# A two-layer decoder on eight cores: row-tiled scores, values in halves, first loads and weight rests in another order

## Chip, cores and metric

One Trainium2 chip, eight NeuronCores. Each core computes one row of the batch with the same program, and nothing is exchanged. The time is that of the slowest core, in microseconds.

## What is computed

x is 100 x 256 on each core, the context 361 x 192. Six blocks are added to x in turn, each on a layer norm of x:

```python
x = x + attn0(ln(x))            # 16 heads of 16, no mask, no output projection
x = x + cross0(ln(x), ctx) @ Wo # 16 heads, 361 keys, masked
x = x + moe0(ln(x))             # shared 512 + 16 experts of 64, 4 chosen in 2 of 4 groups
x = x + attn1(ln(x)) @ Wo + bo  # 16 heads, causal, biases
x = x + cross1(ln(x), ctx)      # one head of 256, biases
x = x + moe1(ln(x))             # 8 experts of 704, 2 chosen
```

All of it is to fp32 precision. The feed forwards compute every expert and weigh the hidden values by the routing.

## The kernel before

The five engines have their queues written out by hand, and counting semaphores order them. TensorE's queue is strictly in the order of the program.

*Layer norm n.* VectorE takes the moments (L657 to L661) and centres x, POOL raises the variance to -1/2 (`inverse_deviation(n)`, L346), VectorE scales to xn (L671), TensorE transposes its two halves (L1009), ScalarE and VectorE evacuate one each (L447, L681).

*Self attention s (0 and 1).* TensorE makes four projections, keys and queries of each half of the heads (`turned_product`, L1019), of two fp32 products each. ScalarE evacuates the queries to qT. The keys are staged as kst: for each head a copy of the 128 rows in which the rows of other heads are zero, by the factor hmask; VectorE stages heads 0 to 7 (L706, L708), POOL heads 8 to 15 (L357) from k1, a copy that ScalarE makes. `scores(g)` is one product of 128 rows with 400 columns, four heads (L1051); in attention 1 a product of identR with causalR (L1050) puts the causal mask under it first. VectorE takes maximum and difference for each group of four (`softmax(g)`, L715, L717), ScalarE the exponential (L478), TensorE turns the four heads (L1059), ScalarE evacuates (L482), TensorE multiplies by V, which has a column of ones (L1066), into bank 7. Between the groups stands a list `fill` of other work: the context's keys of the next block (`x0_keys`, L1103, which waits for ctx and wkv0), or `keep_warm` products on zeros (L1004). At the end VectorE takes all 16 reciprocals (L739), scales 256 columns (L742), and adds them to x (L746), or, in attention 1, TensorE transposes the two halves (L1312), ScalarE evacuates both at once, and an output projection (L1318) is added (L750).

*Cross attention 0.* Keys and queries are split in a rounded fp32r part and a rest. kS, the stacked keys, is put together by DMAs from SP. Per head: two products (L1148, L1149), a minimum with mask bias on VectorE (L784), an exponential on ScalarE (L527), three transposes (L1165), an evacuation, and for each four heads 12 products with values, whose outputs lie in four column tiles of 32 partitions (`x0_values`, L1185). The reciprocals of the sums of four heads are repeated into `rwide` (100 x 128) by VectorE (L794) and transposed (L1175), to scale the output that lies with channels on partitions. Its four groups are projected into x (L1193).

*Cross attention 1.* One head. The query's weight is multiplied with the keys ahead of time (`query_keys`, L1295), so is the query's bias (L1301, a row in bank 3), which is added by a product with ones (L1324).

*Feed forward f.* Weights arrive in chunks (3 for f = 0, 16 for f = 1; eight of the latter are resident, each further one is loaded when the down product eight chunks ahead is done). Each chunk is cut in pieces (6 or 3). A piece is rounded to fp32r by ScalarE (`round_weights`, L457), or, if listed in BY_POOL, by POOL (L369), and its rest is subtracted by POOL (`rests`, L371), or for a few by VectorE (`weight_rest`, L687; DVE_STAGE2 is three pieces of chunk 2 of f = 1). Products are three each, rounded x rounded, rest and mirrored (L1227 to L1229); then silu (L553), gating, transposes (L1257), hiddenTh by ScalarE (L562), hiddenTl by VectorE (L946), and the down product. The pieces of f = 1 are rounded and their rests made in between the work of the earlier blocks, at places written out in each queue; its first four chunks are issued by SP when the second addition to x is done.

*Loads at the start.* SP: x, ctx, wkv0, wq0, wo0, mask, chunk 0. ScalarE's queue: wqkv0, ident, hmask, causal. TensorE starts with `keep_warm(8, 0)`, then waits for ident.

## Time and profile before

| | us |
|---|---|
| median of 3 runs | 156.94 (156.67 to 157.07) |
| profiled execution | 155.69 |
| its span, slowest core (6) | 153.9 |
| spans of the cores | 153.5, 152.1, 153.8, 151.0, 153.3, 152.1, 153.9, 151.0 |

| engine, core 6 | busy us | share |
|---|---|---|
| PE (TensorE matmul) | 138.3 | 90% |
| PEld (its weight loads) | 110.7 | 72% |
| POOL | 106.1 | 69% |
| ACT | 94.6 | 61% |
| DVE (VectorE) | 85.4 | 55% |

The span runs from the first to the last instruction of a core; 1.8 us of the execution lie outside of it. Busy shares are means over stages with different limits.

### The profile page before, as it was taken

Reading aid. Unit: us, or ns where it says so; the run is one execution under the profiler, and the core shown is the slowest. Engines: PE = TensorE matmul, PEld = TensorE weight load, DVE = VectorE, ACT = ScalarE, POOL = GpSimd, SP = SyncE. Lnnn points to the kernel's source line nnn. Section 1 sums busy time; section 2 is a strip of 40 time slices with the busy share of each in tenths; the row PEclk is TensorE's granted clock in tenths of the full one; section 3 lists DMA queues with packets and bytes.
Section 4 is the critical chain, followed back from the end, with each engine's and each line's share of the span. In section 5 each row is a group of like instructions: output and inputs, shape, how many; then the busy total and the mean of one; then the engine's idle time right before and its main releaser. Section 6 shows DMA issues by size and latency. Waiting matters only on the chain.

```text
span 153.9 us, 2714 instructions; the slowest of 8 cores (151.0 to 153.9 us)
## 1 busy us (share of the span) xinstructions
PE 138.3 (90%) x934; PEld 110.7 (72%) x938; DVE 85.4 (55%) x231; ACT 94.6 (61%) x204; POOL 106.1 (69%) x100
## 2 busy tenths in 40 slices
PE   6199999999997998989999878999999699989992
PEld 2086685856864676856685544799999599979992
DVE  0425728699864646996751625534434489735231
ACT  2112676599997598967866572453554999754230
POOL 1306126699849999809999572999087699999800
PEclk9956999999999999999999999999999999999999
DMA  4896725999951999989300000004699999800000
GB/s 97 234 269 201 299 77 139 318 260 295 313 179 32 332 328 355 353 299 403 156 4 0 0 0 0 4 0 122 227 357 305 322 312 317 298 0 0 0 4 27
DMA packets 6429, 27.84 MB, mean 181 GB/s; under 512 B 1692, under 2 KB 3024, under 8 KB 4496
## 3 DMA queue, kind: packets, MB, share of 16 engines
...
q8 instruction: 8, 0.13, 0.3%
q14 instruction: 5, 0.04, 0.1%
...
## 4 chain that ended last, share of the span: by engine, by line
PE 59%; DMA 21%; DVE 9%; issue 4%; ACT 3%; POOL 0%; ACTq 0%; SPq 0%; DVEq 0%
DMA w_raw<-ffn_in 17%; PE ps L1227 8%; PE ps L1228 7%; PE ps L1229 7%; DMA ident<-ident_in 4%; PE ps L1051 4%; PE ps L1019 4%; PE ps L1066 3%; PE ps L1165 3%; PE ps L1059 2%; PE ps L1004 2%; PE ps L1185 2%; PE ps L1295 2%; PE ps L1009 2%; PE ps L1257 2%
## 5 line engine op out<-in xcount | busy, mean ns | idle before, releaser
L371 POOL TENSOR_TENSOR w_rest<-w_raw,w_rounded 128x512 fp32r<-128x512 f32 (+2 forms) x55 | 88.5, 1641 | 13.5 <-ACT w_rounded L457 13.3
L457 ACT ACTIVATE w_rounded<-w_raw 128x704 fp32r<-128x704 f32 (+2 forms) x64 | 44.6, 744 | 8.6 <-DMA w_raw<-ffn_in 8.6
L1227 PE MATMUL ps<-w_rounded,xh 128*100 128x352 f32 (+1 forms) x76 | 25.6, 336 | 0.0
L1228 PE MATMUL ps<-w_rest,xh 128*100 128x352 f32 (+1 forms) x76 | 25.4, 334 | 0.0
L1229 PE MATMUL ps<-w_rounded,xl 128*100 128x352 f32 (+1 forms) x76 | 25.3, 333 | 0.0
L1227 PE MATMUL ps<-w_rounded,hiddenTh 128*100 128x256 f32 x56 | 17.0, 303 | 3.1 <-DVE hiddenTl L946 3.1
L936 DVE SCALAR_TENSOR_TENSOR hidden<-sg,comb,ps 100x352 f32<-100x352 f32 x16 | 9.3, 578 | 15.0 <-PE ps L1229 9.8
L1228 PE MATMUL ps<-w_rest,hiddenTh 128*100 128x256 f32 x56 | 15.8, 281 | 0.0
L1229 PE MATMUL ps<-w_rounded,hiddenTl 128*100 128x256 f32 x56 | 15.6, 279 | 0.0
L687 DVE TENSOR_TENSOR w_rest<-w_raw,w_rounded 128x704 fp32r<-128x704 f32 (+1 forms) x11 | 14.3, 1309 | 0.0
L346 POOL TENSOR_TENSOR rstd<-veps,mhalf 100x1 f32<-100x1 f32 x6 | 3.3, 554 | 15.7 <-DVE veps L661 15.7
L946 DVE TENSOR_TENSOR hiddenTl<-ps,hiddenTh 128x300 fp32r<-128x300 f32 (+2 forms) x19 | 8.8, 462 | 9.5 <-ACT hiddenTh L562 9.2
L1229 PEld LDWEIGHTS ps<-w_rounded,xl 128*100 128x100 f32 x76 | 12.5, 164 | 0.8
L1228 PEld LDWEIGHTS ps<-w_rest,xh 128*100 128x100 f32 x76 | 12.5, 165 | 0.7
L1227 PEld LDWEIGHTS ps<-w_rounded,xh 128*100 128x100 f32 x76 | 12.5, 164 | 0.7
L553 ACT ACTIVATE sg<-ps 100x352 f32<-100x352 f32 (+1 forms) x17 | 8.0, 468 | 7.9 <-PE ps L1229 7.9
L1227 PEld LDWEIGHTS ps<-w_rounded,hiddenTh 128*100 128x100 f32 x56 | 9.2, 164 | 4.0 <-DVE hiddenTl L946 3.9
L562 ACT ACTIVATE hiddenTh<-ps 128x300 fp32r<-128x300 f32 (+2 forms) x19 | 7.8, 409 | 5.3 <-PE ps L1257 5.3
L1004 PE MATMUL ps<-idle 128*128 128x512 bf16 x29 | 9.7, 451 | 1.3 <-DVE idle L753 1.2
L527 ACT ACTIVATE pX<-pX,mx 100x361 f32<-100x361 f32 x16 | 9.5, 598 | 0.5 <-DVE mx L784 0.5
L1228 PEld LDWEIGHTS ps<-w_rest,hiddenTh 128*100 128x100 f32 x56 | 9.3, 166 | 0.0
L1229 PEld LDWEIGHTS ps<-w_rounded,hiddenTl 128*100 128x100 f32 x56 | 9.2, 165 | 0.0
...
## 6 DMA issues: line engine op xcount, KB each, us to landing
...
wkv<-wkv_in SPq DMA_DIRECT2D x1, 384.0 KB, 9.3
```

The costliest lines, as they stand in the source:

```text
L371: pool.tensor_tensor(rest[f][s][:, cols], raw[f][s][:, cols], rounded[f][s][:, cols].bitcast(F32), ALU.subtract).then_inc(weights[f].rest_ ...
L457: act.activation(rounded[f][s][:, cols], raw[f][s][:, cols], ACT.Copy).then_inc(weights[f].rounded, 1)
L527: act.activation(pX[:, h % RING, 0:S], pX[:, h % RING, 0:S], ACT.Exp, scale=-1.0, bias=mx[:, h:h + 1], accum_out=sm[:, h:h + 1]).then_inc( ...
L553: act.activation(gate if f == 0 and c > 0 else sg[c % len(sg)][:, 0:F.W], gate, ACT.Silu).then_inc(q.silu, 1)
L562: act.activation(hiddenTh[c % 2][:, 0:n, :], ps[:, turned_bank(f, c), 0:n * T], ACT.Copy).then_inc(q.hT, 1)
L687: dve.tensor_tensor(rest[1][s][:, cols], raw[1][s][:, cols], rounded[1][s][:, cols].bitcast(F32), ALU.subtract) \
L936: dve.scalar_tensor_tensor(h, sg[c % len(sg)][:, 0:F.W], comb[:, e:e + 1], up, ALU.mult, ALU.mult) \
L946: dve.tensor_tensor(hiddenTl[c % 2][:, 0:n, :], ps[:, turned_bank(f, c), 0:n * T].rearrange("p (b t) -> p b t", b=n), hiddenTh[c % 2][:, 0 ...
L1004: pe.matmul(ps[:, bank, :], idle[:, 0:128], idle[:], start=True, stop=True)
L1227: pe.matmul(out, lh, rh, start=start, stop=False)
L1228: pe.matmul(out, lh, rl, start=False, stop=False)
L1229: return pe.matmul(out, ll, rh, start=False, stop=stop)
```

## The change

Scores of self attention: the keys are staged as two copies for each half (even and odd heads, by a factor `parity`), all by VectorE; k1 and the staging of POOL are gone. Four products of 32 rows for each half, one for each pair of heads, go to four banks. The first scores come after three projections instead of four. The causal products are made once into four banks, ahead of layer norm 3. Values: outputs of the two halves lie in two banks, and reciprocal, scaling, addition (attention 0) or transpose, evacuation, output projection (attention 1) are done for each half. Cross attention 0: rwide is gone; the reciprocals are turned by four products whose stationary operand is one column repeated 32 times. Loads at the start, ScalarE's roundings, POOL's rests and roundings, the row of biases (L1301) and the keep-warm products change their places or numbers. ScalarE's `round_weights(0, 4)` after self attention 0 is gone, a later `round_weights(0, 1)` is `round_weights(0, 2)`, and the 3 pieces inside self attention 1 are 1.

```diff
-        BY_POOL = [(1, 0), (1, 1)]
+        BY_POOL = [(0, 3), (0, 4), (0, 5), (1, 0), (1, 1), (1, 2)]
...
+            return f == 1 and c >= RESIDENT and j == 0
...
+        PROJECTED = (4, 5, 6, 7)
+        CONTEXT_KEY_BANKS = (4, 0)
+        CONTEXT_VALUE_BANKS = (4, 2, 3)
+        ATTENDED = (7, 2)
...
             sp.dma_start(x[:], x_in).then_inc(ld.x, 16)
-            sp.dma_start(ctx[:, :, 0:S], ctx_in).then_inc(ld.kv0, 16)
-            sp.dma_start(wkv0[:], wkv0_in).then_inc(ld.kv0, 16)
+            sp.dma_start(wqkv0[:], wqkv0_in).then_inc(ld.w0, 16)
+            sp.wait_ge(ld.x, 16)
             for dst, src in ((wq0, wq0_in), (wo0, wo0_in)):
                 sp.dma_start(dst[:], src).then_inc(ld.x0, 16)
             sp.dma_start(mask[:], mask_in.partition_broadcast(T)).then_inc(ld.x0, 16)
+            sp.dma_start(causal[:], causal_in).then_inc(ld.const, 16)
...
-            stage_keys(0)
+            for marks in (cand[:, E0:], group[:, NG:], lg1[:, E1:], *(b[:, 0:-TOP] for b in best.values())):
+                pool.memset(marks, MARK).then_inc(pool_made.marks, 1)
+            inverse_deviation(1)
+            pool.wait_ge(ld.x0, 16 * 3)
+            pool.tensor_scalar(mbias[:], mask[:], -1.0, -FMAX, ALU.add, ALU.mult).then_inc(x0.mbias, 1)
             pool.wait_ge(ld.ident, 16)
             pool.wait_ge(ld.const, 16)
             pool.tensor_copy(identR[:], ident[0:T, 0:T]).then_inc(pool_made.causal, 1)
             pool.tensor_copy(causalR[:], causal[:].unsqueeze(1).broadcast_to([T, HG, T])).then_inc(pool_made.causal, 1)
-
-            for marks in (cand[:, E0:], group[:, NG:], lg1[:, E1:], *(b[:, 0:-TOP] for b in best.values())):
-                pool.memset(marks, MARK).then_inc(pool_made.marks, 1)
-            pool.wait_ge(ld.x0, 16 * 3)
-            pool.tensor_scalar(mbias[:], mask[:], -1.0, -FMAX, ALU.add, ALU.mult).then_inc(x0.mbias, 1)
             rests(0, own[0][:1])
-            inverse_deviation(1)
-            rests(0, own[0][1:3])
 
             for g in range(1, GROUPS):
                 for dst, src, ready, heads in ((qmh, qTh, x0.qh, TWICE), (qml, qTl, x0.ql, slice(HG * (g % 2), HG * (g % 2) + HG))):
                     pool.wait_ge(ready, g + 1)
                     pool.tensor_tensor(dst[:, HG * g:HG * g + HG, :], src[:, g, :].bitcast(F32).unsqueeze(1).broadcast_to([128, HG, T]),
                                        hmask[:, heads].unsqueeze(2).broadcast_to([128, HG, T]), ALU.mult).then_inc(x0.staged_pool, 1)
-            rests(0, own[0][3:9])
+            rests(0, own[0][1:9])
...
-            rests(0, own[0][9:11])
+            rests(0, own[0][9:10])
             inverse_deviation(2)
-            rests(0, own[0][11:])
+            rests(0, own[0][10:])
             rests(1, own[1][:4])
             inverse_deviation(3)
             rests(1, own[1][4:6])
-            stage_keys(1)
...
-            act.dma_start(wqkv0[:], wqkv0_in).then_inc(ld.w0, 16)
             act.dma_start(ident[:], ident_in).then_inc(ld.ident, 16)
             act.dma_start(hmask[:], hmask_in).then_inc(ld.hmask, 16)
-            act.dma_start(causal[:], causal_in).then_inc(ld.const, 16)
...
+            act.dma_start(ctx[:, :, 0:S], ctx_in).then_inc(ld.kv0, 16)
+            act.dma_start(wkv0[:], wkv0_in).then_inc(ld.kv0, 16)
...
-            round_weights(0, 4)
...
-            x1_query_keys(1)
             round_weights(1, 2)
             act.wait_ge(scaled.biases, 1)
             self_attention(1)
+            for k in range(KD):
+                act.wait_ge(att[1].aT_mm, k + 1)
+                act.activation(attnT[:, k, :], ps[:, 5, T * k:T * k + T], ACT.Copy).then_inc(att[1].aT_evac, 1)
             round_weights(1, 1)
-            act.wait_ge(att[1].aT_mm, 1)
-            act.activation(attnT[:], ps[:, 5, 0:KD * T], ACT.Copy).then_inc(att[1].aT_evac, 1)
+            x1_query_keys(1)
...
+                def stage_keys(m):
+
+                    dve.wait_ge(a.qk_mm, 2 * m + 1)
+                    keys = ps[:, PROJECTED[2 * m], 0:T].unsqueeze(1).broadcast_to([128, 2, T])
+                    heads = parity[:].unsqueeze(2).broadcast_to([128, 2, T])
                     if s == 0:
-                        dve.tensor_tensor(kst[:, HG * g:HG * g + HG, :], keys, heads, ALU.mult).then_inc(a.staged, 1)
+                        dve.tensor_tensor(kst[:, m], keys, heads, ALU.mult).then_inc(a.staged, 1)
                     else:
-                        dve.scalar_tensor_tensor(kst[:, HG * g:HG * g + HG, :], keys, bqk1[:, 1, m:m + 1], heads,
-                                                 ALU.add, ALU.mult).then_inc(a.staged, 1)
+                        dve.scalar_tensor_tensor(kst[:, m], keys, bqk1[:, 1, m:m + 1], heads, ALU.add, ALU.mult) \
+                            .then_inc(a.staged, 1)
...
                 def softmax(g):
-                    sc = ps[0:T, (1, 0, 3, 2)[g], 0:HG * T].rearrange("p (h k) -> p h k", h=HG)
+                    m, first = g // 2, 2 * (g % 2)
+                    sc = ps[0:T, first:first + 2, 2 * T * m:2 * T * m + 2 * T].rearrange("p b (h k) -> p b h k", h=2)
                     heads = slice(HG * g, HG * g + HG)
-                    dve.wait_ge(a.s_mm, g + 1)
-                    dve.tensor_reduce(mx[:, heads], sc, AX, ALU.max).then_inc(a.mx, 1)
+                    highest = mx[:, heads].rearrange("p (b h) -> p b h", b=2)
+                    dve.wait_ge(a.s_mm, 2 * g + 2)
+                    dve.tensor_reduce(highest, sc, AX, ALU.max).then_inc(a.mx, 1)
                     dve.wait_ge(a.mx, g + 1)
-                    dve.tensor_tensor(P[:, heads, :], sc, mx[:, heads].unsqueeze(2).broadcast_to([T, HG, T]), ALU.subtract) \
+                    dve.tensor_tensor(P[:, heads, :].rearrange("p (b h) k -> p b h k", b=2), sc,
+                                      highest.unsqueeze(3).broadcast_to([T, 2, 2, T]), ALU.subtract) \
                         .then_inc(a.sub, 1)
...
+                for half in range(2):
+                    heads, cols = slice(HPK * half, HPK * half + HPK), slice(128 * half, 128 * half + 128)
+                    o = ps[0:T, ATTENDED[half], 0:HPK * (HD + 1)].rearrange("p (h c) -> p h c", h=HPK)
+                    attended = ps[0:T, 1, cols].rearrange("p (h c) -> p h c", h=HPK) if s == 0 else attn_tok[:, heads, :]
+                    dve.wait_ge(a.pv_mm, 2 * half + 2)
+                    dve.reciprocal(rinv[:, heads], o[:, :, HD]).then_inc(a.rec, 1)
+                    dve.wait_ge(a.rec, half + 1)
+                    dve.tensor_tensor(attended, o[:, :, 0:HD], rinv[:, heads].unsqueeze(2).broadcast_to([T, HPK, HD]), ALU.mult) \
+                        .then_inc(a.o_done, 1)
+                    if s == 0:
+                        dve.wait_ge(a.o_done, half + 1)
+                        added = dve.tensor_tensor(x[:, cols], x[:, cols], ps[0:T, 1, cols], ALU.add)
...
+            dve.tensor_reduce(parity[:], hmask[:, 0:HPK].rearrange("p (j two) -> p two j", two=2), AX, ALU.add) \
+                .then_inc(scaled.parity, 1)
...
-                dve.tensor_copy(rwide[:, g], rinv[:, HG * g:HG * g + HG].unsqueeze(2).broadcast_to([T, HG, 2 * HD])) \
...
-                    for c, j in DVE_STAGE2[:1]:
-                        weight_rest(c, j)
...
+            def keep_warm_split(bank):
+                flat = xh[:].rearrange("p k t -> p (k t)")
+                for n in (T, T, T, T, T, 2 * T, 2 * T, 2 * T):
+                    pe.matmul(ps[:, bank, 0:n], flat[:, 0:128], flat[:, 0:n], start=True, stop=True)
...
+                def scores(m, pair):
+                    pe.wait_ge(a.staged, m + 1)
                     pe.wait_ge(a.q_evac, m + 1)
-                    if s == 1:
-
-                        pe.matmul(ps[0:T, bank, 0:HG * T], identR[:], causalR[:].rearrange("p h t -> p (h t)"), start=True, stop=False)
-                    pe.matmul(ps[0:T, bank, 0:HG * T], qT[:, m, :], kst[:, HG * g:HG * g + HG, :].rearrange("p h t -> p (h t)"),
-                              start=s == 0, stop=True).then_inc(a.s_mm, 1)
+                    if m == 1:
+                        pe.wait_ge(a.sub, pair + 1)
+                    for i in (2 * pair, 2 * pair + 1):
+                        rows = slice(32 * i, 32 * i + 32)
+                        pe.matmul(ps[0:T, i, 2 * T * m:2 * T * m + 2 * T], qT[rows, m, :], kst[rows, m].rearrange("p two t -> p (two t)"),
+                                  start=s == 0, stop=True, skip_group_check=True).then_inc(a.s_mm, 1)
...
+                for u in range(3):
+                    projection(u)
+                scores(0, 0)
+                scores(0, 1)
+                projection(3)
...
-                scores(2)
+                scores(1, 0)
                 turn(0)
-                scores(3)
+                scores(1, 1)
+                pe.wait_ge(a.v_evac, 1)
...
+                def turn_attended(k):
+                    pe.wait_ge(a.o_done, k + 1)
+                    pe.transpose(ps[:, 5, T * k:T * k + T], attn_tok[:].rearrange("p h c -> p (h c)")[:, 128 * k:128 * k + 128],
+                                 ident[0:T, 0:T]).then_inc(a.aT_mm, 1)
+
+                def project_attended(k):
+                    pe.wait_ge(a.aT_evac, k + 1)
+                    return pe.matmul(ps[0:T, 6, 0:D], attnT[:, k, :], wo1[:, k, :], start=k == 0, stop=k == KD - 1)
+
                 for g in range(1, GROUPS):
                     turn(g)
                     values(g - 1)
                     fill[g]()
+                if s == 1:
+                    turn_attended(0)
                 values(GROUPS - 1)
+                if s == 1:
+                    project_attended(0)
+                    keep_warm(1, 1)
+                    turn_attended(1)
+                    keep_warm(2, 1)
+                    project_attended(1).then_inc(a.wo_mm, 1)
...
-            keep_warm(8, 0)
+            keep_warm(10, 0)
...
-                pe.transpose(ps[:, 6 + g % 2, 0:T], rwide[:, g].rearrange("p h c -> p (h c)"),
-                             ident[0:T, 0:T]).then_inc(x0.r_mm, 1)
+                for j in range(HG):
+                    h = HG * g + j
+                    last = pe.matmul(ps[32 * j:32 * j + 32, 6 + g % 2, 0:T], rinv[:, h:h + 1].broadcast_to([T, 32]),
+                                     ident[0:T, 0:T], start=True, stop=True, skip_group_check=True)
+                last.then_inc(x0.r_mm, 1)
...
+                if h == H - 2:
+                    x0_project(0)
                 if h % HG == 3 and h > HG:
                     x0_values(h // HG - 1)
-                if h in (H - 3, H - 2):
-                    x0_project(h - (H - 3))
+            x0_project(1)
...
+            pe.wait_ge(pool_made.causal, 2)
+            for bank in range(BANKS):
+                pe.matmul(ps[0:T, bank, 0:HG * T], identR[:], causalR[:].rearrange("p h t -> p (h t)"), start=True, stop=True)
...
-            query_keys(0, 2)
+            query_keys(0, 4)
+
+            layer_norm(3)
+            keep_warm_split(5)
+            turned_x(3)
+            self_attention(1, [lambda: keep_warm(2, 7), lambda: keep_warm(2, 4), lambda: keep_warm(2, 4), lambda: keep_warm(1, 4)])
+            a = att[1]
 
             for k in range(KD):
                 last = pe.matmul(ps[0:1, 3, 0:S], bqkx[:, 0, k:k + 1], kX[:, k, :], start=k == 0, stop=k == KD - 1)
             last.then_inc(x1.m_mm, 1)
-            layer_norm(3)
-            keep_warm(2, 0)
-            turned_x(3)
-            self_attention(1, [lambda: None, lambda: keep_warm(1, 1), lambda: keep_warm(1, 1), lambda: keep_warm(1, 1)])
-            a = att[1]
-
-            keep_warm(3, 1)
-            pe.wait_ge(a.o_done, 1)
-            for k in range(KD):
-                last = pe.transpose(ps[:, 5, T * k:T * k + T], attn_tok[:].rearrange("p h c -> p (h c)")[:, 128 * k:128 * k + 128],
-                                    ident[0:T, 0:T])
-            last.then_inc(a.aT_mm, 1)
-            keep_warm(2, 2)
-            pe.wait_ge(a.aT_evac, 1)
-            for k in range(KD):
-                last = pe.matmul(ps[0:T, 6, 0:D], attnT[:, k, :], wo1[:, k, :], start=k == 0, stop=k == KD - 1)
-            last.then_inc(a.wo_mm, 1)
-
-
+            query_keys(1, 0)
+            context_values(1, 4, wkvx).then_inc(x1.v_mm, 1)
...
```

## Rows read from the trace of the kernel before

**Rows 1.** First line of the page; granted clock and GB/s in 40 slices of 3.85 us.

```profile
span 153.9 us, 2714 instructions; the slowest of 8 cores (151.0 to 153.9 us)
...
PEclk9956999999999999999999999999999999999999
...
GB/s 97 234 269 201 299 77 139 318 260 295 313 179 32 332 328 355 353 299 403 156 4 0 0 0 0 4 0 122 227 357 305 322 312 317 298 0 0 0 4 27
```

**Rows 2.** Timeline, core 6, additions to x: start, us, engine, line, what.

```profile
23.35 0.42 DVE L746 TENSOR_TENSOR x<-x,ps 100x256 f32<-100x256 f32 x1
...
84.90 0.42 DVE L750 TENSOR_TENSOR x<-x,ps 100x256 f32<-100x256 f32 x1 [2.09 <-PE ps L1318]
...
151.21 0.42 DVE L972 TENSOR_TENSOR x<-x,ps 100x256 f32<-100x256 f32 x1 [1.41 <-PE ps L1229]
```

**Rows 3.** Timeline, core 7, first and last addition to x.

```profile
19.60 0.42 DVE L746 TENSOR_TENSOR x<-x,ps 100x256 f32<-100x256 f32 x1
...
148.23 0.42 DVE L972 TENSOR_TENSOR x<-x,ps 100x256 f32<-100x256 f32 x1 [1.40 <-PE ps L1229]
```

**Rows 4.** Timeline, core 0, first and last addition to x.

```profile
21.45 0.42 DVE L746 TENSOR_TENSOR x<-x,ps 100x256 f32<-100x256 f32 x1
...
150.86 0.42 DVE L972 TENSOR_TENSOR x<-x,ps 100x256 f32<-100x256 f32 x1 [1.40 <-PE ps L1229]
```

**Rows 5.** Timeline, core 6, the first 12 us (in brackets: idle before, releaser).

```profile
5.36 0.43 DVE L657 BATCH_NORM_STATS2 stats<-x 100x6 f32<-100x256 f32 x1 [4.23 <-DMA x<-x_in]
...
7.56 0.60 PE L1009 MATMUL ps<-ident,xn 100*128 100x100 f32 x2 [3.15 <-DMA ident<-ident_in]
...
8.80 3.58 PE L1019 MATMUL ps<-xnT,wqkv 128*128 128x100 f32 x16
```

**Rows 6.** Timeline, core 7, projections, first scores, first softmax passes.

```profile
7.56 2.00 PE L1019 MATMUL ps<-xnT,wqkv 128*128 128x100 f32 x16
...
9.39 1.51 PE L1051 MATMUL ps<-kst,qT 128*100 128x400 f32 x4
...
10.87 0.57 DVE L717 TENSOR_TENSOR P<-ps,mx 100x400 f32<-100x400 f32 x1
```

**Rows 7.** DMA issues, core 6: size, us from issue to landing.

```profile
wkv<-wkv_in SPq DMA_DIRECT2D x1, 384.0 KB, 9.3
```

**Rows 8.** Timeline, core 6, TensorE in the first cross attention.

```profile
40.64 0.45 PE L1165 MATMUL ps<-ident,pX 100*128 100x100 f32 x3
...
41.06 0.72 PE L1185 MATMUL ps<-pXT,vS 128*32 128x100 f32 x24
```

**Rows 9.** Timeline, core 6, POOL from the end of the query staging.

```profile
34.06 3.77 POOL L371 TENSOR_TENSOR w_rest<-w_raw,w_rounded 128x512 fp32r<-128x512 f32 x3
37.78 0.61 POOL L369 CAST w_rounded<-w_raw 128x512 fp32r<-128x512 f32 x1
...
49.31 0.56 POOL L346 TENSOR_TENSOR rstd<-veps,mhalf 100x1 f32<-100x1 f32 x1
```

**Rows 10.** Timeline, core 6, first feed forward.

```profile
58.35 0.79 ACT L457 ACTIVATE w_rounded<-w_raw 128x704 fp32r<-128x704 f32 x1 [0.82 <-DMA w_raw<-ffn_in]
...
63.35 2.23 DVE L687 TENSOR_TENSOR w_rest<-w_raw,w_rounded 128x704 fp32r<-128x704 f32 x1
...
66.13 0.36 PE L1227 MATMUL ps<-w_rounded,hiddenTh 128*100 128x256 f32 x1 [0.98 <-DVE hiddenTl L946]
```

**Rows 11.** Timeline, core 7, end of the first feed forward.

```profile
58.67 3.17 DVE L687 TENSOR_TENSOR w_rest<-w_raw,w_rounded 128x704 fp32r<-128x704 f32 x1
...
62.37 0.36 PE L1227 MATMUL ps<-w_rounded,hiddenTh 128*100 128x256 f32 x1 [1.79 <-DVE hiddenTl L946]
...
64.21 2.61 PE L1295 MATMUL ps<-kX,wqxT 128*128 128x361 f32 x4
```

**Rows 12.** Timeline, core 6, row of biases, and transposes of layer norm 4.

```profile
68.91 1.38 PE L1301 MATMUL ps<-kX,bqkx 128*1 128x361 f32 x4
...
87.68 0.34 PE L1009 MATMUL ps<-ident,xn 100*128 100x100 f32 x2
```

114 lines of the change are left out of this document (36 added, 78 removed).

## Prediction, made before the changed kernel ran

> **What bounds the kernel now.** I read the page's first lines and its slices. TensorE's granted clock falls towards half in the third and fourth slice, and is at or near full in all others. The cores end between 151.0 and 153.9 us, and the time is that of the slowest, core 6 [rows 1]. The profiled execution took 155.69 us, 1.8 us around that span, and 1.25 us below the median of 156.94 us.
>
> Then I read the timeline of VectorE for the six additions to x, which cut the kernel into six stages. On core 6 the first starts at 23.35, the fourth at 84.90 and the last at 151.21 us [rows 2]; on core 7 the first at 19.60 and the last at 148.23 [rows 3]. Core 7 leads by 3.75 us after the first self attention and by 2.98 us at the end. What is won in the first stage is therefore mostly still there at the end, though every later stage has transfers of its own. Core 0 is the warning: it ends its first stage at 21.45, 1.9 us before core 6, and ends at 150.86, only 0.35 us before it [rows 4].
>
> Why is core 6 late at first? x lands at 5.36, the identity matrix only at 7.56; TensorE's warm-up products end at 4.4, it idles 3.15 us, and the granted clock falls towards half in the next two slices, so the projections take 3.58 us [rows 1, 5]. On core 7 the same projections take 2.00 us [rows 6].
>
> **Part by part.**
>
> *Loads at the start (first stage).* Now wqkv0 leads ScalarE's queue, ahead of ident, and competes with x. After: x leads SP's queue with wqkv0 behind it, ident and hmask lead ScalarE's queue; ctx and wkv0 go behind the table load, at about 4.4 us, and wq0, wo0, mask, causal wait on SP for x. Beside x stand only 70 KB then, and the second and third slice move 234 and 269 GB/s [rows 1]. I take x at 3.6 us (bounds 3.0, and 5.4 as now) and ident before it is wanted. The projections start 3.0 us or so after x where ident is no limit: 6.6. wqkv0 is the other condition: 0.87 MB have moved by about 6.1 us at those rates. I take a start at 6.7 against 8.80: 2.1 us. With ten warm-up products instead of eight (the eight took 3.2 us, from 1.2 to 4.4) TensorE is busy to about 5.3, the transposes follow within half a microsecond, and the gap that took the clock is gone. From start of the projections to x this stage took 14.55 us on core 6 and 12.04 us on core 7 [rows 2, 3, 5, 6]: 2.5 us of clock, of which I take 2.2. The other side: x0_keys stands in TensorE's queue ahead of turn(1), and waits for ctx and wkv0. wkv0 took 9.3 us to land [rows 7]; issued at 4.9 that would be 14.2, while x0_keys comes up at about 6.7 + 5.2 = 11.9. By the bytes ahead of them (2.4 MB at about 260 GB/s) it is near 12.3. I take 0.4 us of wait, bounds 0 and 2.3.
>
> *Row-tiled scores.* Now four products of 400 columns over 128 rows, two records each, 0.335 us per record: 0.67 us a group [rows 6]; VectorE stages 2x400 columns (1.06 us) and POOL as many (1.66 us) from a copy of ScalarE's. After: pairs of 32-row products with 200 columns, two heads each, and one staging of 200 columns for each half (0.40 us by the 128x200 rows). If the two of a pair overlap, a pair takes 0.34 us, if not, 0.67 as now. No trace row shows row tiles; the nearest are the 24 records of L1185, which are column tiles of 100 columns at 0.72 us in all: 0.03 us each, against 0.12 us for the untiled 100-column records of L1019 [rows 6, 8]. I take the overlap. But eight passes of VectorE (L715, L717), 0.57 us each and 0.60 with the step between them [rows 6], then bind in both self attentions, so only the start of that chain counts: three projections instead of four ahead of the first scores, and half a score: 0.5 us in each self attention. Without overlap TensorE binds instead, which costs 1.0 us in each.
>
> *Halved values.* After the last values product come now a reciprocal, a 256-column product, and the addition of 256 columns, which takes 0.42 us [rows 2]; half of the heads is done earlier, and the rest is on half the columns: about 0.15 us less in the product and in the addition's predecessors each, 0.35 us in all. In the second self attention the tail from 82.09 to 84.90 also has two transposes, one evacuation, and a product of 1.11 us: with the first half ahead of time 1.0 us less. Fillers grow there from 3 to 7 behind the groups (0.22 us each), but VectorE and ScalarE are waited for anyway: I charge 0.4 us. The causal product of the first group, 0.2 us, leaves the path too, moved with the three others to a place where TensorE waits for layer norm. Second self attention: -0.5 - 1.0 - 0.2 + 0.4 = -1.3 us.
>
> *First cross attention.* ScalarE is full from 30.8 to 43.8, and now rounds two pieces instead of one ahead of it: +0.1 us. The turned reciprocal was one transpose (0.09 us by spacing, L1175) after a VectorE copy of 0.23 us, which is hidden; now it is four column-tiled products, eight records at 0.03 = 0.24 us. Two of the four lie in the tail, where TensorE binds: +0.3 us. I take +0.35 (bounds 0 and 1.0). POOL's rests are now behind inverse_deviation(1); with mbias 0.50, the two casts 0.79 and one rest 1.27 it is back for the queries 3.1 us after rstd, which is when they come.
>
> The 24 column tiles of L1185 start 0.42 us after three transposes that take 0.26 us by their spacing elsewhere, so a change to tiles costs at most 0.16 us; the way back shows none [rows 8]. The change adds some 16 such changes on TensorE's own path; I take 0, because VectorE binds where most of them stand, and 16 x 0.16 = 2.6 us as the other end. The Trainium skill (TensorEngine Tiling (Array Packing), Key Properties) speaks against the change here: switching the tiling mode drains TensorE. By that rule the sum would have up to these 2.6 us more.
>
> *POOL and the first feed forward.* POOL rounds six pieces itself instead of two, and its last rests of chunk 1 come ahead of inverse_deviation(2). From the end of the staging at 34.06: 2 rests 2.5, six pairs of cast and rest at 1.92 = 11.5, the router's splits 1.15, one rest 1.26: rstd at 50.5, where it is now at 49.31 already late behind two rests of POOL's own, since nothing but POOL's queue holds it [rows 9]. Layer norm is 1.2 us later. On core 6 that is covered: ScalarE waits for the weights of the next feed forward until 58.35 before silu(1) may go [rows 10]; on core 7, which has no such wait, it isn't. Against it: VectorE does three rests of the second feed forward now, and one (2.23 us on core 6, 3.17 on core 7) stands ahead of hiddenTl(2), for which TensorE waits 0.98 and 1.79 us [rows 10, 11]. Without it the wait is gone, and with it the fall of the clock to 0.5 that follows it on cores 0, 5 and 7 (the four records of L1295 take 2.61 us on core 7, where the four equally wide ones of L1301 take 1.38 on core 6) [rows 11, 12]. POOL takes those three at 1.73, having lost 1.67 of key staging and with 4.35 us idle before inverse_deviation(3): covered. I take -0.5 us (bounds -1.5, +0.7).
>
> *Second cross attention.* The row of biases (L1301, 1.38 us) moves from ahead of layer norm 3, where it costs 0.1, to behind the output projection. There TensorE is the last at the transposes: L1324, L1295 and L1029 fill it from the addition at 84.9 to the transposes at 87.68, without an idle wait ahead of them [rows 2, 12]. So its 1.3 us are paid in full: +1.3.
>
> *Second feed forward.* Fed by transfers that each follow a down product; POOL starts it with nine rests instead of seven, ends them at 111.3 and isn't wanted before 111.7. Nothing.
>
> Sum: first stage -2.1 - 2.2 - 0.5 - 0.35 + 0.4 + 0.15 for the parity reduction ahead of the staging (eight columns, one of VectorE's smallest instructions) = -4.6; cross attention +0.35; feed forward -0.5; self attention -1.3; cross attention +1.3. That is -4.75 us for core 6. Cores 2 and 0 have less to win at first and more later, so I take -4.5: 151.2 us for the profiled execution, and 152.4 us against the median.
>
> **Rivals.**
> 1. The context is late: x0_keys waits 2.3 us instead of 0.4, which gives 154.3. For it, the 9.3 us of wkv0; against it, less is ahead of it. Chance 0.14.
> 2. Row tiles don't overlap: 1.0 us more in each self attention, 154.4. For it: no row shows one. Chance 0.12. The Trainium skill (TensorE: Matmul & The Clock Gate, The cost: per-tile semaphore tail) says that increments on every tile are made one after the other, about 26 ns each; every tile here has one, and by that the sum would have 0.4 us more, an estimate for the 16 tiles of both attentions.
> 3. TensorE pays for each change to tiles and back, by draining: half of the 2.6 us lies on the path, and more where TensorE is full; 153.9. Chance 0.05.
> 4. The lead is absorbed: with all cores early, the weights' arrival doesn't follow, as on core 0, which kept 0.35 of its 1.9 us. It costs about 2 us, 154.4. Chance 0.13.
> 5. x and ident don't come earlier, so the change of the queues does nothing: of the first stage only 0.85 us and a little of the clock are won; 155.5. Chance 0.06.
> 6. Slower: TensorE falls to half clock in both self attentions, since its products are on 32 rows and it waits more for VectorE. The 14.55 us of core 6 hold some 6 us at half clock and are 2.5 longer than core 7's, so a whole stage costs 3.2 or more; and the 2.2 us of clock aren't won in the first. With 3.2 in each that is 2.2 + 3.2 + 3.2 above the forecast less what it hides, about 159. It decides once more than 4.5 us are lost, so from both stages. Chance 0.07.
> 7. Better, 150: the wait at hiddenTl gives its 1.8 us on every core, and the biases are hidden. Chance 0.06.
>
> The forecast itself has 0.37.
>
> **How the numbers follow.** 152.4 us; its own range is 151 to 154. The range for all takes in cases 1 to 5 and their bounds, and leaves out the slower one and half of the best: 150.4 to 156.0. About 0.3% (0.5 us) is what can be told from no change. Faster: the forecast, cases 1 to 5 except where two or three of them meet, and 7: 0.87. Within 0.3%: 0.04, from two of them meeting. Slower: 0.09, case 6 and 0.02 from three meeting.
>
> **What would show it.** Right: ident and x are no wait after 4 us; the granted clock is at 1 from the first projection on; the first addition to x starts at about 18.7 on all cores; scores of a pair take 0.34 us; the first turned reciprocal has no copy ahead of it; TensorE has no wait ahead of the last down product of the first feed forward; 1.3 us more from the fourth addition to L1331. Wrong: L1103 waits on a transfer; the clock at 0.5 in a self attention; ScalarE waits on w_raw at the same time as now though x comes 4 us sooner.

## The result: 5% slower, and the profile after

| | before | after |
|---|---|---|
| median, us | 156.81 (156.08 to 157.07, 4 runs) | 164.67 (163.97 to 165.97, 4 runs) |
| ratio to before | | 1.052 (95% interval 1.044 to 1.060) |
| profiled execution, its slowest span | 155.69, 153.9 | 164.39, 162.6 |
| spans of the cores | 151.0 to 153.9 | 148.7, 154.4, 153.8, 149.6, 149.6, 154.6, **162.6**, 147.2 |

The forecast was 152.4 with 0.87 for faster and 0.09 for slower. Of the experiments below the medians take in all executions, and the ratios leave out those more than 1.5% above the fastest of their kernel, or with one die's cores at a lower clock (the longest, of e1: 198.31 us, all cores at a mean clock of 0.65 to 0.76).

The page after, first line and granted clock, in slices of 4.07 us (answers to [rows 1]):

```profile
span 162.6 us, 2824 instructions; the slowest of 8 cores (147.2 to 162.6 us)
...
PEclk9975555589999995999999999999999999999999
```

Before, two slices stood at 5 and 6. Now five in a row stand at 5, between a 7 and an 8: core 6 runs at half clock from 9.9 to 33.8 us. (The single 5 farther on is a fall at the head of the first feed forward.) The timeline of VectorE shows where its time went; additions to x on core 6, the second half of the first one (L733), the fourth and the last (answers to [rows 2]):

```profile
29.29 0.29 DVE L733 TENSOR_TENSOR x<-x,ps 100x128 f32<-100x128 f32 x1
...
93.44 0.42 DVE L739 TENSOR_TENSOR x<-x,ps 100x256 f32<-100x256 f32 x1 [1.49 <-PE ps L1077]
...
159.92 0.42 DVE L953 TENSOR_TENSOR x<-x,ps 100x256 f32<-100x256 f32 x1 [1.40 <-PE ps L1239]
```

The same on core 7 (answers to [rows 3]), and the first and last on core 0 (answers to [rows 4]):

```profile
18.88 0.29 DVE L733 TENSOR_TENSOR x<-x,ps 100x128 f32<-100x128 f32 x1
...
43.14 0.42 DVE L827 TENSOR_TENSOR x<-x,ps 100x256 f32<-100x256 f32 x1 [0.77 <-PE ps L1202]
62.32 0.42 DVE L953 TENSOR_TENSOR x<-x,ps 100x256 f32<-100x256 f32 x1 [1.75 <-PE ps L1239]
78.94 0.42 DVE L739 TENSOR_TENSOR x<-x,ps 100x256 f32<-100x256 f32 x1 [1.49 <-PE ps L1077]
...
144.40 0.42 DVE L953 TENSOR_TENSOR x<-x,ps 100x256 f32<-100x256 f32 x1 [1.40 <-PE ps L1239]
```

```profile
19.09 0.29 DVE L733 TENSOR_TENSOR x<-x,ps 100x128 f32<-100x128 f32 x1
...
145.96 0.42 DVE L953 TENSOR_TENSOR x<-x,ps 100x256 f32<-100x256 f32 x1 [1.40 <-PE ps L1239]
```

Cores 0 and 7 did what was forecast: first addition at 19, end 4.9 and 3.8 us sooner than before. Core 6 is 10.4 us behind core 7 after one stage and 15.5 us at the end. In each of the four executions one or two cores have a span of 160 to 164 us at a mean clock of 0.906 to 0.916, and it is another core each time (6; then 1; then 1 and 7; then 3 and 7). The time is that of the slowest core, so a trap that takes 6 of 32 cores is paid in every execution. (A trapped core, here and below, is one that loses its clock in the first stage and doesn't get it back in that stage.)

The head of the first stage, TensorE on core 6 (answers to [rows 5]), and on core 4 the projections and scores:

```profile
1.19 4.45 PE L985 MATMUL ps<-idle 128*128 128x512 bf16 x10 [1.19 <-DVE idle L742]
5.56 0.59 PE L995 MATMUL ps<-ident,xn 100*128 100x100 f32 x2
...
9.37 2.35 PE L1005 MATMUL ps<-xnT,wqkv 128*128 128x100 f32 x12 [2.55 <-DMA wqkv<-wqkv_in]
11.65 1.00 PE L1036 MATMUL ps<-kst,qT 32*100 32x200 f32 x8
```

```profile
7.28 1.55 PE L1005 MATMUL ps<-xnT,wqkv 128*128 128x100 f32 x12 [0.45 <-DMA wqkv<-wqkv_in]
8.82 0.74 PE L1036 MATMUL ps<-kst,qT 32*100 32x200 f32 x8
9.49 0.69 PE L1005 MATMUL ps<-xnT,wqkv 128*128 128x100 f32 x4
```

The wait for ident is gone, a wait for wqkv0 of 0.45 to 2.55 us has taken its place. In this execution the clock fell on the four cores that waited longest (2.08, 2.14, 2.46, 2.55 us) and stayed up on the four that waited 0.45 to 1.91. Core 4 also answers to [rows 6]: four score products of 32 rows start at 8.82 and the next product at 9.49, so a pair takes 0.33 us, half of the 0.67 us that a product of 400 columns over 128 rows takes [rows 6] and so the time of one of the two: row tiles do overlap.

A fall that is soon over and one that stays are to be told apart. Busy time by stretch (the last three columns are granted clock, DMA share, GB/s), core 6, then core 1:

```profile
12.00:16.00 4.00, 4.00 (x20) 2.33 (x16) 2.75 (x6) 1.22 (x3) 0.00 (x0) 0.50 0.69 210
16.00:24.00 8.00, 8.00 (x37) 5.59 (x33) 2.83 (x5) 2.74 (x6) 0.00 (x0) 0.50 0.35 146
24.00:32.00 8.00, 8.00 (x34) 6.39 (x34) 3.07 (x12) 1.09 (x3) 1.32 (x4) 0.50 0.71 198
```

```profile
12.00:16.00 4.00, 4.00 (x20) 2.37 (x16) 2.80 (x6) 1.21 (x3) 0.00 (x0) 0.53 0.82 199
16.00:24.00 8.00, 8.00 (x67) 6.34 (x64) 4.62 (x12) 3.34 (x7) 0.00 (x0) 1.00 0.51 177
```

Core 1 is back at full clock at 15.8 us, much as the cores that fell before the change were by 15.2 us at the latest, and lost about 4 us. Core 6 stays at half through the whole attention, though TensorE is busy in every microsecond from 12 us on, and comes back only at 33.8 us, at the end of the context's keys and values. From 12 to 16 us the two cores do nearly the same work, as the first line of each shows.

What competes with wqkv0, DMA issues on ScalarE's queue, core 6, and the us from wkv0's issue to its landing (answers to [rows 7]):

```profile
1.72 0.65 ACTq L432 DMA_DIRECT2D ctx<-ctx_in  x1
2.40 0.60 ACTq L433 DMA_DIRECT2D wkv<-wkv_in  x1
```

```profile
wkv<-wkv_in ACTq DMA_DIRECT2D x1, 384.0 KB, 10.7
```

The later stages on core 7: POOL and TensorE at layer norm 2 (answers to [rows 9]), and the row of biases (answers to [rows 12]):

```profile
44.56 1.27 POOL L365 TENSOR_TENSOR w_rest<-w_raw,w_rounded 128x512 fp32r<-128x512 f32 x1
45.79 0.56 POOL L349 TENSOR_TENSOR rstd<-veps,mhalf 100x1 f32<-100x1 f32 x1
```

```profile
46.79 0.56 PE L995 MATMUL ps<-ident,xn 100*128 100x100 f32 x2 [1.26 <-DVE xn L655]
...
78.77 1.38 PE L1321 MATMUL ps<-kX,bqkx 128*1 128x361 f32 x4
...
83.97 1.43 PE L1332 MATMUL ps<-mX,xnT 128*100 128x361 f32 x4 [0.45 <-DVE xnT L665]
```

### The profile page after: what moved, and what is told of

It reads as the page before. It is cut to its first block, busy times and chain, and to the rows that moved or that the text cites. A ratio compares the mean times of both kernels' runs of the same rounds, so it can differ in the third digit from the quotient of the medians.

```text
span 162.6 us, 2824 instructions; the slowest of 8 cores (147.2 to 162.6 us)
## 1 busy us (share of the span) xinstructions
PE 150.2 (92%) x992; PEld 118.4 (73%) x992; DVE 81.7 (50%) x230; ACT 92.6 (57%) x199; POOL 110.7 (68%) x103
## 4 chain that ended last, share of the span: by engine, by line
PE 66%; POOL 13%; DMA 9%; DVE 4%; issue 2%; ACT 2%; SPq 0%; DVEq 0%; ACTq 0%
PE ps L1237 11%; PE ps L1238 11%; PE ps L1239 11%; POOL w_rest L365 7%; DMA wqkv<-wqkv_in 5%; PE ps L1052 5%; DMA w_raw<-ffn_in 5%; PE ps L1005 3%; PE ps L1108 3%; PE ps L1015 3%; PE ps L1044 3%; PE ps L1267 3%; PE ps L1036 2%; PE ps L985 2%; POOL w_rounded L363 2%
## 5 line engine op out<-in xcount | busy, mean ns | idle before, releaser
L365 POOL TENSOR_TENSOR w_rest<-w_raw,w_rounded 128x704 fp32r<-128x704 f32 (+2 forms) x58 | 94.1, 1656 | 5.0 <-ACT w_rounded L447 4.6
L447 ACT ACTIVATE w_rounded<-w_raw 128x704 fp32r<-128x704 f32 (+2 forms) x60 | 42.3, 751 | 5.7 <-DMA w_raw<-ffn_in 5.7
L1237 PE MATMUL ps<-w_rounded,xh 128*100 128x352 f32 (+1 forms) x76 | 26.3, 346 | 0.0
L1238 PE MATMUL ps<-w_rest,xh 128*100 128x352 f32 (+1 forms) x76 | 25.9, 340 | 0.0
L1239 PE MATMUL ps<-w_rounded,xl 128*100 128x352 f32 (+1 forms) x76 | 25.8, 339 | 0.0
L985 PE MATMUL ps<-idle 128*128 128x512 bf16 x35 | 12.3, 472 | 1.2 <-DVE idle L742 1.2
L671 DVE TENSOR_TENSOR w_rest<-w_raw,w_rounded 128x704 fp32r<-128x704 f32 x8 | 10.7, 1333 | 0.0
L776 DVE CUSTOM_DVE_ANT_0 pX<-ps,mbias 100x361 f32<-100x361 f32 x16 | 8.2, 528 | 2.1 <-PE ps L1155 2.1
```

Source lines behind the costliest of these rows:

```text
L365: pool.tensor_tensor(rest[f][s][:, cols], raw[f][s][:, cols], rounded[f][s][:, cols].bitcast(F32), ALU.subtract).then_inc(weights[f].rest_ ...
L447: act.activation(rounded[f][s][:, cols], raw[f][s][:, cols], ACT.Copy).then_inc(weights[f].rounded, 1)
L671: dve.tensor_tensor(rest[1][s][:, cols], raw[1][s][:, cols], rounded[1][s][:, cols].bitcast(F32), ALU.subtract) \
L776: dve.tensor_tensor_reduce(pX[:, h % RING, 0:S], ps[0:T, h % BANKS, 0:S], mbias[:], 1.0, FMAX, ALU.add, ALU.min, mx[:, h:h + 1]).then_inc( ...
L985: pe.matmul(ps[:, bank, :], idle[:, 0:128], idle[:], start=True, stop=True)
L1237: pe.matmul(out, lh, rh, start=start, stop=False)
```

## Experiments

Two theories on the first stage: A, the wait for wqkv0 takes the clock and is the whole loss; B, the new attention doesn't get a lost clock back.

**e1: the wait filled.**

```diff
             layer_norm(0)
-            keep_warm(2, 0)
+            keep_warm(10, 0)
             turned_x(0)
```

> The changed kernel with ten keep-warm products instead of two between the transposes of the first layer norm and the first projections, that is where TensorE waited 0.45 to 2.55 us for wqkv0. Theory A (the wait for wqkv0 takes the clock: the cores that waited 2.08 us or more fell to 0.5, those that waited 1.91 us or less did not): granted clock 1 on all cores through the first stage, the first addition to x between 18.7 and 20.5 us on every core, spans of 147 to 151, time about 150.5 to 152. Theory B (the row-tiled attention itself is too thin and the clock falls or stays down in it whatever stands ahead): at least one core still shows a stretch at 0.5 inside the self attention, time 156 or more.

Measured: 155.24 us, ratio 0.989 (0.981 to 0.998). The clock is 1 through the first stage on all cores, the first addition starts at 19.66 to 20.76. On core 6:

```profile
6.18 2.32 PE L985 MATMUL ps<-idle 128*128 128x512 bf16 x10
8.34 1.52 PE L1005 MATMUL ps<-xnT,wqkv 128*128 128x100 f32 x12
```

Nine microseconds come back from eight keep-warm products. So the new attention keeps a full clock where it has one; that part of B is wrong. The 3 to 5 us missing against the expected 150.5 to 152 are in later stages: in the profile the first feed forward takes 21.4 and 20.7 us on cores 0 and 6, whose clock falls to 0.5 at its head, and cores 0 to 3 show a granted clock of 0.81 in part of it, against 18.8 to 19.2 on cores 4, 5 and 7.

**e2 and e3: the order of the loads against the attention.** e2 is the changed kernel with the old loads, e3 the kernel before with the new ones. The diff of e2; e3's is the same the other way round:

```diff
-            sp.dma_start(wqkv0[:], wqkv0_in).then_inc(ld.w0, 16)
-            sp.wait_ge(ld.x, 16)
+            sp.dma_start(ctx[:, :, 0:S], ctx_in).then_inc(ld.kv0, 16)
+            sp.dma_start(wkv0[:], wkv0_in).then_inc(ld.kv0, 16)
...
+            act.dma_start(wqkv0[:], wqkv0_in).then_inc(ld.w0, 16)
             act.dma_start(ident[:], ident_in).then_inc(ld.ident, 16)
```

> The changed kernel with the loads of the kernel before: wqkv0 first on ScalarE's queue, then ident, hmask, causal; x, ctx, wkv0 on SP's. Theory A: the wait is then the one for ident, 2.5 to 3.2 us, so the clock still falls on some cores as in the kernel before; the wait at the projections is gone. If only the wait matters and the attention behind it is as good as the old one at getting the clock back, the time is 152 to 154. Theory B (once down, the new attention does not get the clock back, where the old one did by 12 to 15 us): a core that falls stays at 0.5 into the next stage as core 6 did, time 158 to 165 even with the old loads.

> The kernel before with the new order of loads alone (its warm-up of eight products kept). Theory A: TensorE waits up to 2.5 us for wqkv0, the clock falls on some cores. Theory B: the old attention, with four 400-column score products over 128 rows right behind the projections, brings the clock back by about 16 us on each core, so no core runs at 0.5 until 33 us and the time is 155 to 158, within 1% of the kernel before. If instead the late weights alone cost the 8 us, this kernel is at 162 or more too.

Measured: e2 164.64 us, ratio 1.053 (1.044 to 1.062), as slow as the changed kernel. e3 156.62 us, ratio 0.999 (0.995 to 1.004), although its core 6 waited 2.79 us for wqkv0 and was at half clock from 8 to 15 us: the old attention brings it back. The loads' order alone is worth nothing, in either kernel, and the loss goes with the changed kernel; e4 and e5 put it down to the attention. In e2's profile four cores (0, 4, 5, 6) were caught; ident, again behind wqkv0, is waited for there (1.57 to 2.21 us on these four).

**e4: more products inside the attention.** The wait is left as it is.

```diff
                 scores(1, 0)
+                if s == 0:
+                    keep_warm(2, 7)
                 turn(0)
                 scores(1, 1)
+                if s == 0:
+                    keep_warm(2, 7)
...
-            self_attention(0, [lambda: x0_keys(0, 0), lambda: x0_keys(0, 1), lambda: keep_warm(1, 0), lambda: keep_warm(1, 0)])
+            self_attention(0, [lambda: x0_keys(0, 0), lambda: x0_keys(0, 1), lambda: keep_warm(3, 0), lambda: keep_warm(3, 0)])
```

> The changed kernel, its wait for wqkv0 untouched, with keep-warm products added inside the first self attention: two behind each of the last two pairs of scores, three instead of one behind the third and fourth group. Theory B: cores still fall to 0.5 at about 8 us, but come back by about 18 us, so none is at 0.5 past 20 us: time 155 to 158. If density inside the attention has nothing to do with it, one core stays at 0.5 to about 33 us and the time is 163 to 167.

Measured: 157.50 us, ratio 1.005 (1.001 to 1.010). Four cores fell in its profile, all were back by 16 us. But on each of them the clock was back before the first added product ran; on core 4, the last of them, at 15.3 us:

```profile
15.86 0.60 PE L985 MATMUL ps<-idle 128*128 128x512 bf16 x2
```

So the profile doesn't show the added products at work. The count over all executions does: cores with a span of 159 us or more, the trapped ones, are 6 of 32 in the changed kernel and 14 of 32 in e2, but none of 88 in e4 and none of 80 in e3. What TensorE does inside the attention decides whether a fallen clock returns.

**e5: 128 rows in place of 32.** The same number of score products and columns.

```diff
-                        rows = slice(32 * i, 32 * i + 32)
+                        rows = slice(0, 128)
```

> The changed kernel, its wait for wqkv0 untouched, with the score products of the self attentions over all 128 rows instead of 32 rows each: the same four products of 200 columns for each half, so that no two can run beside each other. The zeros that keep heads apart are not there for all 128 rows, so this leaves the separation of the heads out; everything behind the scores takes the same instructions. Theory B1 (the 32-row products are what does not get the clock back): no core stays at half past 20 us, as with the old attention; a pair of products takes 0.67 us instead of 0.33, VectorE waits for it, and the time is 157 to 160. Theory B2 (it is the thin mixture behind them, short products of 17 and 100 columns with less keep-warm and no 400-column products, whatever their rows): one core still stays at half to about 33 us, time 164 to 168.

Measured: 156.48 us, ratio 1.000 (0.996 to 1.003), with none of 80 cores trapped (the longest span is 156.7 us) where the changed kernel has 6 of 32. B1 is right. Core 7 waited 3.48 us, longer than any core of the changed kernel, and was back at 16 us:

```profile
9.98 2.85 PE L1005 MATMUL ps<-xnT,wqkv 128*128 128x100 f32 x12 [3.48 <-DMA wqkv<-wqkv_in]
12.63 2.88 PE L1036 MATMUL ps<-kst,qT 128*100 128x200 f32 x8
```

```profile
12.00:16.00 4.00, 4.00 (x16) 3.70 (x16) 1.98 (x4) 0.25 (x1) 0.00 (x0) 0.50 1.03 359
16.00:24.00 8.00, 8.00 (x68) 7.04 (x68) 4.59 (x11) 4.44 (x10) 0.00 (x0) 1.00 0.23 85
```

At half clock these eight records take 2.88 us, the row-tiled ones 1.00 (core 6 above). The halved time of the scores is what the kernel wanted, and with it goes the work that used to bring the clock back. e5 changes the rows in use and the time of the products together; which of the two counts is not shown. The price of lost overlap can be read too: self attention 1 takes 17.35 us instead of 16.62.

**e6, e8: two later stages mended, each on top of e1.** e6 puts the row of biases into the fills of self attention 1, e8 the deviation of layer norm 2 ahead of POOL's rest.

e6:

```diff
...
-            self_attention(1, [lambda: keep_warm(2, 7), lambda: keep_warm(2, 4), lambda: keep_warm(2, 4), lambda: keep_warm(1, 4)])
+            self_attention(1, [lambda: None, lambda: bias_row(0), lambda: bias_row(1), lambda: None])
...
-                last = pe.matmul(ps[0:1, 3, 0:S], bqkx[:, 0, k:k + 1], kX[:, k, :], start=k == 0, stop=k == KD - 1)
...
```

e8:

```diff
-            rests(0, own[0][9:10])
             inverse_deviation(2)
-            rests(0, own[0][10:])
+            rests(0, own[0][9:])
```

> The kernel with ten keep-warm products ahead of the projections, and the row of biases of the second cross attention (1.30 us in full behind the output projection) put into the fills of self attention 1: its two halves stand in place of the keep-warm products behind groups 2 and 3, and the fills behind groups 1 and 4 are gone. If TensorE binds in the fills as the trace says (5.28 us from the first transposes to the last values against 4.83 before), self attention 1 is 16.5 us, 0.1 to 0.2 less than the 16.62 now, and the next stage 9.1 instead of 10.41: 1.4 us less on each core from the third to the fifth addition, time 153 to 154.5. The rival: the weight of the row in the queue pushes values back and self attention 1 takes 17.0 or more, so that half is lost.

> The kernel with ten keep-warm products ahead of the projections, and POOL's last rest ahead of the deviation of layer norm 2 (1.27 us) put behind it. TensorE waits 1.27 us ahead of the transposes of layer norm 2 on every core; with this it waits 0 to 0.3. The first feed forward should lose 1.0 to 1.2 us on each core (18.8 to 19.2 down to 17.7 to 18.1 on those without a fall of the clock), and the fall of the clock at its head, seen on cores 1, 2, 4 and 5 of the changed kernel, should be gone: time 153.5 to 154.5. The rival: a product of the feed forward then waits for the rest that was put back, and nothing is won.

Measured: e6 152.80 us, ratio 0.975 (0.967 to 0.984). Self attention 1 takes 16.88 us and the next stage 8.91, together 25.79 instead of 27.04: 1.25 won. The rival was right on a quarter of a microsecond; that TensorE's queue pushed the values back is the likely reason. e8 152.61 us, 0.974 (0.967 to 0.981): TensorE's wait of 1.23 to 1.30 us ahead of the transposes of layer norm 2 is at most 0.40, and no core falls at the head of the first feed forward, where two did in e1's profile and five (1, 2, 4, 5 and 6) in that of the changed kernel. That stage takes 17.9 us on cores 1 and 5, a full microsecond less than where the clock held in e1 (18.8 to 19.2), but 18.4 to 20.0 on the other six: there other waits take over part of the gain, such as 1.30 us for VectorE's hidden values on core 6.

**e7, e11, e10: the first cross attention.** e7 (on e1) restores the repeated reciprocals and the single transpose, e11 (on e1) the places of the first two projections in TensorE's queue and of the third reciprocal's evacuation on VectorE, e10 both on top of the mends of e6 and e8. The diffs show TensorE's part.

e7:

```diff
...
-                for j in range(HG):
-                    h = HG * g + j
-                    last = pe.matmul(ps[32 * j:32 * j + 32, 6 + g % 2, 0:T], rinv[:, h:h + 1].broadcast_to([T, 32]),
-                                     ident[0:T, 0:T], start=True, stop=True, skip_group_check=True)
+                pe.transpose(ps[:, 6 + g % 2, 0:T], rwide[:, g].rearrange("p h c -> p (h c)"),
+                             ident[0:T, 0:T]).then_inc(x0.r_mm, 1)
```

e11:

```diff
...
-                if h == H - 2:
-                    x0_project(0)
                 if h % HG == 3 and h > HG:
                     x0_values(h // HG - 1)
-            x0_project(1)
+                if h in (H - 3, H - 2):
+                    x0_project(h - (H - 3))
```

> The kernel with ten keep-warm products ahead of the projections, and the reciprocals of the first cross attention turned as before the change: VectorE repeats them into a 100 x 128 tile, TensorE turns each with one transpose. If the four column-tiled products are what made that stage longer (0.66 us of TensorE spacing at each place against 0.28), it goes from 24.26 back to 23.4 to 23.6 us on undisturbed cores, time 154.3. If their place in the order of the queue (first projection later) is the cause, it stays at 24.1 or more.

> The kernel with ten keep-warm products ahead of the projections, the four column-tiled products for the reciprocals kept, but the first two projections of the cross attention's output, and VectorE's evacuation of the third reciprocal, at their places before the change. Theory P (the place of the projections costs 0.6 us, the tiles little): the stage is 23.6 to 23.8 us on undisturbed cores. Theory Q (tiles and place cover each other: undoing one alone wins nothing, as undoing the tiles alone won nothing): 24.1 to 24.3.

> The same three mends, and the first cross attention wholly as before the change: repeated reciprocals and one transpose each, the first two projections of its output ahead of and behind the last transposes. The stage should go from 24.26 to 23.4 to 23.6 us on undisturbed cores, and the time to 149.5 to 150.6. If the stage keeps its 24.3 us even so, its loss comes from what ScalarE and POOL now do in it.

Measured, stage time on the fastest cores of each profile: 24.26 us in the changed kernel, 24.3 in e7, 23.98 in e11, 23.57 in e10, 23.50 before. Undoing the tiles alone wins nothing, the order alone 0.3, both 0.7: two parts of the edit cover each other, and 23.98 lies between what Theory P and Theory Q gave. Times: e7 154.61 us, 0.986 (0.977 to 0.995); e11 154.87, 0.989 (0.979 to 0.998), with one execution of 164.36 us, core 0 alone trapped at a mean clock of 0.916; e10 153.03, 0.976 (0.968 to 0.983), from which the 0.7 us can't be told.

**e9, e15: the three mends together** (e1, e6, e8), in two sets of runs.

> Three mends of the changed kernel together: ten keep-warm products ahead of the projections, the row of biases as fills of self attention 1, and POOL's deviation of layer norm 2 ahead of its last rest. If the gains add up (each alone gave about 2 us against the fill alone, 155.24 to 152.80 and 152.61), the time is 150.3 to 151.3. The rival: they share one gain, since each happened to meet fewer falls of the clock; then it stays at 152.0 to 152.8.

> The kernel of the three mends once more, in five rounds: 151.3 to 152.3, a ratio of 0.965 to 0.972 to the kernel before.

Measured: e9 154.18 us, ratio 0.970 (0.960 to 0.979), which rests on two executions, 151.67 and 152.06 us, and leaves out two, 156.30 and 164.54; e15 152.51 us, 0.973 (0.970 to 0.976). This beats both kernels, the one before by 3.9 us (152.51 against 156.44 in the same set). But e15 is no better than e6 or e8 alone by more than can be told, so the rival of a shared gain holds at least in part. The trap is still there too: one of the six executions of e15 took 162.08 us, with core 5 alone at a mean clock of 0.925, and the ratio leaves it out.

**e12: the kernel before with its wait filled.**

```diff
-            keep_warm(8, 0)
+            keep_warm(19, 0)
             pe.wait_ge(ld.ident, 16)
```

> The kernel before, its warm-up made 19 keep-warm products instead of 8, so that TensorE is busy until the identity matrix lands; nothing else. If the fall of the clock at the head of the first stage is all that stands between its cores (3.75 us between cores 6 and 7), every core ends its first stage at 19.6 to 21 us and the time is 154 to 155.3. If other things set the slowest core, it stays within 0.5 us of 156.7.

Measured: 157.93 us, ratio 1.009 (1.004 to 1.014). Its cores end the first stage at 20.10 to 22.17 us with a full clock, and four of them give it back in the next, which takes 26.7 to 28.6 us instead of 23.5. ScalarE and POOL on core 7:

```profile
22.36 2.19 ACT L457 ACTIVATE w_rounded<-w_raw 128x512 fp32r<-128x512 f32 x4 [3.76 <-DMA w_raw<-ffn_in]
```

```profile
23.07 1.27 POOL L371 TENSOR_TENSOR w_rest<-w_raw,w_rounded 128x512 fp32r<-128x512 f32 x1 [5.05 <-ACT w_rounded L457]
24.30 0.56 POOL L346 TENSOR_TENSOR rstd<-veps,mhalf 100x1 f32<-100x1 f32 x1
```

The deviation of layer norm 1 stands behind a rest, the rest behind a rounding, and the rounding waits for chunk 0's transfer: 2.44 to 3.76 us on these four cores, whose clock then falls to 0.5 in the cross attention. Two cores that were as early (1 and 3, at 20.16 and 20.42 us) found their chunk there and took 23.5 us. The change took this rounding and this rest out of the way; that this is why filling the wait pays in the changed kernel and not in the one before is likely, but no run puts them back.

**e13, e14: ctx and wkv0 issued later.**

```diff
+            act.wait_ge(ld.x, 16)
             act.dma_start(ctx[:, :, 0:S], ctx_in).then_inc(ld.kv0, 16)
```

> The changed kernel with one wait more: ScalarE's queue issues ctx and wkv0 only when x has landed (about 3.5 us), not at 1.72 and 2.42 us. Theory C (they compete with wqkv0, 655 of the 1,590 KB in flight): wqkv0 lands about 1.5 us sooner, TensorE waits 0 to 1.2 us instead of 0.45 to 2.55, the clock stays at 1 on all or all but one core, and the time is 152.5 to 156. Theory D (wqkv0 is late by its own place behind x): TensorE still waits 2 us or more on some cores, one of them keeps half clock to about 33 us, and the time is 163 to 166.

> The three mends (fill of ten, row of biases as fills, deviation of layer norm 2 first) and ctx and wkv0 behind x. The fill of ten ends at about 7.5 to 8 us and covers the wait for wqkv0 either way, so the start of the first stage gains at most 0.5 us on the cores where wqkv0 landed at 8.2 or later; against it, the context's keys could wait for wkv0. Time 151 to 152, within 0.5 of the three mends alone.

Measured: e13 165.35 us, ratio 1.057 (1.053 to 1.061); e14 162.99, 1.044 (1.039 to 1.049). wqkv0 came only 0.3 us sooner (the projections start at 7.92 us in the mean of eight cores against 8.23), so the competition of ctx and wkv0 explains little of the delay. The wait went to the context's keys. In e13 core 7 kept its clock past the projections, but wkv0, issued at 3.95 us, took 13.9 us to land, and then:

```profile
17.93 1.54 PE L1109 MATMUL ps<-ctx,wkv 96*128 96x362 f32 x2 [5.44 <-issue]
```

```profile
12.00:16.00 4.00, 0.49 (x4) 0.15 (x4) 2.09 (x4) 1.15 (x3) 0.00 (x0) 0.99 0.97 322
16.00:24.00 8.00, 6.07 (x26) 4.78 (x26) 0.54 (x1) 1.91 (x4) 0.00 (x0) 0.50 0.09 38
24.00:32.00 8.00, 8.00 (x33) 6.39 (x33) 3.25 (x12) 0.98 (x2) 1.50 (x4) 0.50 0.59 191
```

All eight cores of e14 fell this way, and none came back before 28 us. This is theory B's second half shown by another wait: a clock lost inside this attention stayed lost until the context's keys and values. One lost ahead of the scores often returns: core 5 of e13 fell at 8 us, was back at 15, fell again behind the second wait and stayed at half until 35.

## Why the prediction was wrong

**The step that failed** is in the first term: "the gap that took the clock is gone", with its 2.2 us of clock. The gap moved from ident to wqkv0, because the start at 6.7 us was too early: the prediction took wqkv0 as landed by about 6.1 us, from bytes and rates, and the projections, waiting for it, started at 7.28 to 9.37. x landed at 3.55 us (3.6 forecast) and ident was no wait, so the condition the prediction named as "the other condition" took over. Part of its working was wrong by a plain reading: ctx and wkv0 were taken as issued at about 4.4 us, behind the table load, and were issued at 1.72 and 2.40, beside wqkv0; but e13 shows that this is worth 0.3 us only. Why else wqkv0 is late stays open. And the clock that the gap takes, worth 2.2 us in the sum because the core of the kernel before had got it back, cost core 6 11 us here.

**The rival that came true** was the slower one, in another shape. It asked for half clock in both self attentions, at 3.2 us or more each, and so got 0.07. In fact the second attention never fell, and the first alone cost core 6 8.5 us (19.92 from projections to addition against 11.43 on core 7), plus 2.5 in the next stage (26.76 against 24.26). Its price was read from the old attention, where only 2.5 us were lost because the clock came back. e5 gives the return back with score products over 128 rows, e4 with more keep-warm products: the edit took away work of this kind. A price read from a stage holds for the work that stage had.

The Trainium skill (TensorE: Matmul & The Clock Gate, HAM oscillation — how this bites in real kernels) describes a kernel whose waits for transfers throttle TensorE again and again. The falls here are of that kind, behind 2.08 to 2.55 us of waiting for wqkv0, though each core has this wait only once.

**The other terms.**
- *Row tiles overlap*: right, 0.33 us a pair against 0.34. Rival 2 is out. Its half microsecond in self attention 1 is there only together with the 0.2 forecast for the causal product: the last difference starts 10.15 us after the third addition instead of 10.63, 0.48 for both.
- *Changes of tiles*: no price at the scores, where two changes and four products fit into the 0.67 us of core 4; about 0.2 us at the turned reciprocals (on core 7 the three transposes ahead of them hold TensorE for 0.35 us, elsewhere 0.20 to 0.26, and the eight records for 0.31 instead of 0.24). The Trainium skill (TensorEngine Tiling (Array Packing), Key Properties) has the switch drain TensorE; no row here shows more than this 0.2.
- *Halved values, self attention 1*: forecast -1.3, measured -0.47 (16.62 against 17.09). The tail gave 0.8 of its 1.0, but the term of 0.4 for seven keep-warm products was half of what they cost: the last values start at 13.76 instead of 13.44 us though the last difference is 0.48 sooner, 0.8 lost in TensorE's queue, about what the four added fillers of 0.22 us come to.
- *Wait for the context* +0.4: none in the changed kernel.
- *First cross attention* +0.35: +0.76, within its bounds; the place of the projections had been left out.
- *First feed forward* -0.5: 19.2 us on cores whose clock holds against 20.95 on core 6 before, with no wait ahead of the last down product, as forecast, and more than the bound of -1.5. But the later deviation lets the clock fall at its head on five cores, core 6 among them, which then take 20.7 to 20.8. That the deviation's delay is "covered" was wrong; e8 puts up to 1 us on it.
- *Second cross attention* +1.3: +1.47, right in place and nearly in size; e6 shows that it could be hidden.
- *The lead is absorbed* (rival 4): not in the changed kernel, where core 7 is 0.7 us ahead of its time before after the first stage and 3.8 us at the end; true of four cores of the kernel before (e12).

Why one core at half clock misses the return that others make at 15 us in the same kernel was not settled. Cores 1 and 6 of the changed kernel did nearly the same work from 12 to 16 us, and only core 1 made it. Nor does the length of the wait alone decide on the fall: in e13 cores 4 and 5 fell after 1.39 and 1.86 us and core 6 held after 2.18.
